# Taking the maximum over 25 gathered rows with five elementwise maxima instead of one strided reduction

### Which function is being tuned?

```python
S = 25
pri = -jnp.arange(N, dtype=jnp.float32)
scores = jnp.where(mask, pri, neg_inf)
vals, idx = jax.lax.top_k(scores, S)
valid = vals > neg_inf
feats = jax.vmap(lambda x, i: x[i])(X, idx)
feats = jnp.where(valid[..., None], feats, neg_inf)
agg = feats.max(axis=2)
...
agg = jnp.where((degree <= S)[..., None], jnp.maximum(agg, 0.0), agg)
h = jnp.concatenate([X, agg], axis=-1)
out = jax.nn.relu(jnp.einsum('bnf,fo->bno', h, W) + b)
```

### What was edited?

The one reduction over a strided view is replaced by four elementwise maxima in place over halves of the slot (12, 6, 3 and 2 rows of 128 floats; the fourth takes in rows 2 and 24) and a fifth into `agg`. Each waits for the one before it.

```diff
                 dve.wait_ge(gather_done[t % SLOTS], b * (16 * S * of_slot) + 16 * S * (t // SLOTS + 1))
-                nc.vector.tensor_reduce(agg[:, t, :], gathered[:, t % SLOTS, :].rearrange("p (k c) -> p c k", k=S),
-                                        AX.X, ALU.max).then_inc(gather_free, 1)
+                rows = gathered[:, t % SLOTS, :].rearrange("p (k c) -> p k c", c=C)
+                for n in (12, 6, 3):
+                    step(nc.vector.tensor_tensor(rows[:, 0:n, :], rows[:, 0:n, :], rows[:, n:2 * n, :], ALU.max))
+                    step.settle()
+                step(nc.vector.tensor_tensor(rows[:, 0:2, :], rows[:, 0:2, :], rows[:, 2:S:S - 3, :], ALU.max))
+                step.settle()
+                nc.vector.tensor_tensor(agg[:, t, :], rows[:, 0, :], rows[:, 1, :], ALU.max).then_inc(gather_free, 1)
```

### Where does the old version spend its time?

One profiled execution on the slowest core, in us unless ns is written; L12 is line 12 of the kernel. 1 busy time (PEld: TensorE's weight loads), 2 busy tenths in 40 slices (PEclk: granted clock), 3 DMA queues, 4 the chain that ended last, 5 costly groups with the idle time before them and its releaser, 6 DMA issues.

```text
span 2423.5 us, 47541 instructions
## 1 busy us (share of the span) xinstructions
PE 1344.3 (55%) x17749; PEld 1111.0 (46%) x17749; DVE 1665.0 (69%) x4752; ACT 1040.4 (43%) x2065; POOL 1654.8 (68%) x1677
## 2 busy tenths in 40 slices
PE   0110046855766446845767445845667446764777
PEld 0010034744655434734656434734546335643665
DVE  7443368956896578956897578956898488954463
ACT  1420035533565245533475245533475244633373
POOL 4777777777787777777787777877787777772000
PEclk9975567866887667867878667867878757876788
DMA  4743343234323343234323443235313442231000
GB/s 142 163 79 69 60 76 66 58 68 97 78 41 78 74 81 65 55 68 96 77 41 70 82 81 67 53 68 96 77 42 67 82 72 58 44 59 30 1 3 10
DMA packets 104220, 163.11 MB, mean 67 GB/s; under 512 B 28571, under 2 KB 70181, under 8 KB 103973
## 3 DMA queue, kind: packets, MB, share of 16 engines
q0 software_dynamic: 51200, 104.96, 25.7%
q1 hardware_dynamic: 52772, 54.87, 7.3%
HBM read 151.33 MB, written 8.39 MB: 66 GB/s over the span
## 4 chain that ended last, share of the span: by engine, by line
POOL 68%; issue 22%; PE 4%; DVE 2%; ACT 2%; DMA 1%; SPq 1%; POOLq 0%; ACTq 0%; DVEq 0%
POOL gathered L418 67%; PE ps_acc L1127 2%; ACT edges L858 1%; PE ps_acc L1132 1%; POOL idle L410 1%; PE ps_acc L1087 1%; SPq L345 0%; DMA adj_in<-in_adj_dram 0%; DVE cols L625 0%; DVE cols L614 0%; ACT cols L912 0%; PE ps_x L1013 0%; DVE agg L541 0%; DVE edges L575 0%; DMA gathered<-h_table,index 0%
## 5 line engine op out<-in xcount | busy, mean ns | idle before, releaser
L418 POOL DMA_INDIRECT gathered<-h_table,index x1600 | 1639.2, 1025 | 519.3 <-issue 468.1
L1127 PE MATMUL ps_acc<-part,edges 128*128 128x66 bf16 (+1 forms) x9216 | 828.9, 225 | 137.9 <-DVE edges L573 110.8
L541 DVE TENSOR_REDUCE agg<-gathered 128x128 f32<-128x3200 f32 x64 | 359.4, 5616 | 416.5 <-DMA gathered<-h_table,index 416.5
L1132 PE MATMUL ps_acc<-npart,mask 128*128 128x129 bf16 (+1 forms) x6144 | 623.6, 212 | 0.4 <-issue 0.4
L1127 PEld LDWEIGHTS ps_acc<-part,edges 128*128 128x128 bf16 x9216 | 529.4, 99 | 176.0 <-DVE edges L573 88.9
L912 ACT ACTIVATE cols<-ps_acc,e 128x33 f32<-128x33 f32 (+1 forms) x768 | 195.9, 369 | 602.2 <-PE ps_acc L1132 569.4
L1132 PEld LDWEIGHTS ps_acc<-npart,mask 128*128 128x128 bf16 x6144 | 435.4, 100 | 35.8 <-issue 0.5
L573 DVE TENSOR_TENSOR edges<-edges,mask 128x1024 bf16<-128x1024 bf16 x352 | 223.5, 687 | 32.9 <-ACT edges L858 32.9
L858 ACT ACTIVATE edges<-ps_s,s_steep 128x1024 bf16<-128x1024 f32 x192 | 207.3, 1203 | 0.0
L1001 PE MATMUL ps_small<-quad_bits,mask_next 128*128 128x32 bf16 x512 | 23.6, 181 | 297.5 <-DVE top_int L524 290.0
L1013 PE MATMUL ps_x<-ident,h 128*128 128x128 f32 x256 | 81.6, 402 | 183.7 <-ACT h L816 182.5
(11 more groups left out here) (124 smaller groups left out, 1857.9 us busy)
## 6 DMA issues: line engine op xcount, KB each, us to landing
adj_in<-in_adj_dram SPq DMA_DIRECT2D x64, 512.0 KB
gathered<-h_table,index POOLq DMA_INDIRECT x1600
edges<-in_x_dram SPq DMA_DIRECT2D x8, 512.0 KB, 6.0
h_table<-edges SPq DMA_DIRECT2D x8, 512.0 KB, 3.2
x_next<-in_x_dram SPq DMA_DIRECT2D x8, 512.0 KB, 5.7
h<-h_table SPq DMA_DIRECT2D x8, 512.0 KB, 4.2
out_dram<-xc SPq DMA_DIRECT2D x16, 256.0 KB
w_sb<-in_L_gnn_W_dram SPq DMA_DIRECT2D x1, 128.0 KB
```

Of the source, the lines that this page charges most:

```text
L418: nc.gpsimd.indirect_dma_start(out=gathered[:, t % SLOTS, k * C:(k + 1) * C], out_offset=None, in_=rows, in_offset=bass.IndirectOffsetOnAx ...
L541: nc.vector.tensor_reduce(agg[:, t, :], gathered[:, t % SLOTS, :].rearrange("p (k c) -> p c k", k=S), AX.X, ALU.max).then_inc(gather_free, 1)
L1127: nc.tensor.matmul(acc[:, g * 2 * D1:(g + 1) * 2 * D1], edges[:, g0 + g, j, t * P:(t + 1) * P], part[:, k, at:at + 2 * D1], start=(j == g ...
L1132: ins = nc.tensor.matmul(acc_v[:, :, 1, :], mask[:, j, t * P:(t + 1) * P], npart[:, k, at:at + HG * D1].rearrange("p (h d) -> p h d", h=HG ...
```

### What were the times without the change?

| what | before |
|---|---|
| median of 3 runs | 2430.01 us (2427.81 to 2430.51) |
| span of the profiled execution | 2423.5 us |
| VectorE busy | 1665.0 us (69%), 4752 instructions |
| GpSimd busy | 1654.8 us (68%), 1677 instructions |
| TensorE matmul busy | 1344.3 us (55%) |
| ScalarE busy | 1040.4 us (43%) |
| chain that ended last, by engine | POOL 68%, issue 22%, PE 4%, DVE 2%, ACT 2% |
| GpSimd before a gather, idle by cause | 468.1 us issue, 51.2 us its own small operation at L410 |
| VectorE before the maximum, idle | 416.5 us, waiting for the gathers' DMA |

### What happened to the run time?

New time over old: 1.0305, so slower.

The changed kernel takes 2502.28 us (median of 4 runs, 2499.66 to 2509.42) against 2429.98 us (median of 4); the ratio is 1.0305 with a 95% interval of 1.0288 to 1.0322. The profiled execution spans 2498.0 us against 2423.5 us, 74.5 us more.

A forecast was written before the change was run, and what follows sets the result against it. GpSimd's gathers were taken to bound the kernel until the last one starts at 2202.7 us. Holds of 1.3 us for each of 63 maxima, 83 us, less 1.5 us saved at the end, gave 2511 us, range 2484 to 2545.

The forecast's parts named there:

- GpSimd sets the pace while it gathers: Until the last gather starts at 2202.7 us, GpSimd issues 1600 gathers, mean 1.025 us, and never waits for VectorE.
- Five elementwise maxima take 4.1 us in place of 5.6: VectorE's maxima per tile: 4.1 us instead of 5.6; only the very last saving lies on the path, 1.5 us.
- An operation with two inputs in SBUF holds a gather that starts within it, and the reduction does not: Gathers starting in a new maximum stand until it is nearly done; one inside a reduction takes 0.94 us, undisturbed.
- 81 us expected: Whole kernel: 83 us of held gathers less 1.5 us saved at the end, giving 2511 us, 3.3% slower.
- the sum: Gathers beside the maxima: 1.3 us for each of 63 maxima, 83 us in all, less the 1.5 us.
- The third maximum was to hold a gather for about 0.3 us: In each tile, the next gather falls 1.25 us later into the third maximum and waits about 0.3 us more.
- The first was to hold one for 1.0 us in the mean: In each tile, one gather always starts in the first maximum, blocking for 1.63 us; mean wait 1.0 us.
- That the whole sequence would hold a gather (2630 us): Rival: gathers stand through all the maxima, up to 3.9 us each, time near 2630 us; no separate chance given.
- That the elementwise maxima would leave room for the gather (2428 us): Rival: gathers pass beside the maxima, only the end's 1.5 us remain, about 2428 us; within 0.2% had chance 0.04.

### Why was the prediction right?

**GpSimd sets the pace while it gathers: right.** Both kernels issue 1600 gathers with the same 519.3 us of idle time, and the spans differ by 74.5 us, where the gathers took 74.8 us longer (1,025 to 1,071 ns in the mean). The roughly 100 us that VectorE got back went into waiting for the gathers' DMA, 416.5 to 567.8 us.

**Five elementwise maxima take 4.1 us in place of 5.6: right.** The first takes 1.76 us, and the last sequence runs from 2281.97 to 2286.09 us, 4.12 us. Only that last one is on the path. From the start of the last gather to the end the kernel took 220.8 us before and 220.3 after; that is 0.5 us less where 1.5 were expected, a difference too small to judge from two single traces.

**An operation with two inputs in SBUF holds a gather that starts within it, and the reduction does not: right, and this is the cause of the slowdown.** A gather is held when it takes longer than its usual 0.94 us. In the trace before, 275 gathers started within the reductions and none was held. After, 49 gathers that started within a first maximum were held for 42.0 us, 63 within a third for 21.2 us, and 14 that a run of the attention's minima (elementwise, two bfloat16 inputs in SBUF, up to eight in a row) already held were held on through the first maximum, another 23.4 us. With one extra two-input maximum of 1536 floats ahead of the old reduction, which saves nothing, the kernel took 2485.7 us against 2433.06; with an extra one-input MAX8 over the same 1536 floats, 1.76 us like the maximum, it took 2409.76. The two differ by 76 us, by the second input and by what they write. The writes are not it: of 41 gathers that started within a two-input operation of 128x512 floats 37 were held, and of 10 within one of the same size and length with an input in PSUM none. Six reductions in place of one, four of them writing into the slot, took 2409.51 us. With only the first maximum kept and one reduction behind it, the kernel was 58 us slower than before (2483.41 and 2425.19).

The Trainium skill has this on its page "SBUF — State Buffer", in the section "Who interferes with whom": a VectorE instruction with two SBUF inputs contends with a GpSimd instruction that reads SBUF, since its second input comes over the read interface that both share, and `tensor_reduce` never contends. The traces agree on both: a gather that started 0.40 us into a first maximum stood 1.23 us on top of its usual 0.94, and none of the 275 within reductions did. The same section of the Trainium skill reports that `tensor_tensor` was seen not to stall a DMA of GpSimd's; the indirect gathers here take their row numbers from `index` in SBUF and are stalled, and the measurement decides.

**The size, 81 us expected and 72 measured (2511 against 2502 us): the maxima cost what was forecast, and a shift that the sum had no term for took some of it back.** The third maximum was to hold a gather for about 0.3 us in each of 63 tiles and held it for 0.34, 21.2 us in all. The first was to hold one for 1.0 us in the mean, 63 us in all. It held 49 that started in it for 42.0 us and the 14 that came held from a run of minima for 1.67 us each, 23.4 us: 65.4 us, 1.04 us a tile. So the maxima cost 86.6 us, where the sum had 83 (its own 1.3 us for 63 tiles is 82). That some gathers would arrive already held was not foreseen, and its cost was met by the mean all the same. What the sum left out is that longer gathers move all later ones against the attention's own two-input operations, as the two traces show. The minima by themselves held gathers for 86.9 us before and 74.9 us after (98.3 less the 23.4), 12 us less, and the remaining operations for 41.9 and 42.1 us. Then 86.6 - 12.0 + 0.2 gives the 74.8 us that the gathers took longer (128.8 to 203.6 us of hold in all). The forecast did not know this shift's size or sign. In the kernel with the extra MAX8 the minima's hold fell by 18 us, twice the 9 us by which the forecast missed, so that it came this near is in part luck.

**The rivals.** That the whole sequence would hold a gather (2630 us) failed where the gather started fresh: it was let go 0.13 us before the end of the first maximum. Nor was it so behind a run of minima: a gather that took 7.15 us there stood through the run and the first maximum, and was let go 0.13 us before that one's end. That the elementwise maxima would leave room for the gather (2428 us) was wrong: no gather that started 0.05 us or more into a first maximum got through undisturbed.

### What carries over to other kernels?

When GpSimd issues the DMAs that set the pace, price a VectorE operation by its inputs as well as by its length: here one with two inputs in SBUF cost GpSimd up to 1.67 us of its own 1.76, and a reduction cost it nothing, even though the whole took 1.5 us longer. Before making an engine with slack faster, look in the trace for a like operation beside the engine without slack; here one such pair of rows forecast the result. And where the gathers fall against runs of two-input operations can itself move the time by about 1%.

### What did the runs show that was not expected?

- More work for VectorE made the kernel faster: an unused one-input pass of 1.76 us a tile took it from 2433.06 to 2409.76 us. In the traces the gathers' starts moved against the runs of two-input minima, whose hold is 68.9 us where it was 86.9.
- A held gather is let go just before the end of a VectorE operation, never in its middle: 0.09 to 0.13 us before it for all 325 held gathers of the changed kernel and 0.11 to 0.13 us for the 202 of the kernel before (held: more than 0.06 us over the median).
- It can be held across several operations. In the changed kernel this happened 110 times, and each time the next operation also had two inputs in SBUF and started before the one ahead had ended. At none of the waits between the maxima was a gather held on. But 73 times it was let go where two such operations overlapped, so what decides there stays open.
- The hold counts only at a gather's start: the gather under way when the first maximum began at 1182.15 us ended after its usual 0.94 us.
